# First layer of a two-layer graph attention: the upper branch's two value halves in one matmul of 258 columns

## The diff under test

The two halves of the upper branch now lie side by side in a value row, and one matmul of 258 columns, under the mask read as the first fp8 kind alone, puts their sums into two stretches of the bank. The lower branch keeps its two matmuls of 129 columns into a third stretch. The second half of the lower branch begins at column 393 of a row of 522 columns. ScalarE drains a bank in two copies, one of them undoing the lift; VectorE adds the upper halves and later joins the lower sums in a step of its own, and the steps behind it come one block later. The split of the values, until now one instruction for both branches, becomes two.

```diff
         self.kind_stride = PARTS * self.part_stride
-        self.row_stride = aligned(2 * self.kind_stride)
+        if heads == 1:
+            low_half = aligned(self.part_cols) + self.part_stride
+            self.starts = [0, self.width, aligned(self.part_cols), low_half]
+            self.row_stride = low_half + self.part_stride
+        else:
+            self.row_stride = aligned(2 * self.kind_stride)
...
-        def parts(q, part):
-
-            return (L.values[:, 0, group(q), 0:2 * L.kind_stride]
-                    .rearrange("p t (k q w) -> p k t q w", k=2, q=PARTS)[:, :, :, part, 0:W])
-
-        def bank_sums(i, branch):
-            return banks[i][:, branch * W:(branch + 1) * W]
+        def part(q, branch, half):
+            begin = L.starts[branch * PARTS + half]
+            return L.values[:, 0, group(q), begin:begin + W]
+
+        def above_sums(i, half):
+            return banks[i][:, half * W:(half + 1) * W]
+
+        def below_sums(i):
+            return banks[i][:, 2 * W:3 * W]
...
             def high(q):
                 act.wait_ge(full_ready, q + 1)
-                nc.scalar.activation(parts(q, 0), full[:, :, :, :],
+                nc.scalar.activation(part(q, 0, 0), full[:, 0, :, :], ACT.Copy)
+                nc.scalar.activation(part(q, 1, 0), full[:, 1, :, :],
                                      ACT.Copy).then_inc(high_ready, 1)
 
             def lift(q):
                 act.wait_ge(rest_ready, q + 1)
-                nc.scalar.activation(parts(q, 1), rest[:, :, :, :], ACT.Copy,
+                nc.scalar.activation(part(q, 0, 1), rest[:, 0, :, :], ACT.Copy, scale=FINE_LIFT)
+                nc.scalar.activation(part(q, 1, 1), rest[:, 1, :, :], ACT.Copy,
                                      scale=FINE_LIFT).then_inc(split_ready, 1)
 
             def take_low(p):
+                if p:
+                    act.wait_ge(y_ready, p)
                 for i in range(IT):
                     if i < IT - 1:
                         act.wait_ge(bank_done, p * (IT - 1) + i + 1)
                     else:
                         act.wait_ge(block_used, (p + 1) * nb)
-                    nc.scalar.activation(low[:, i, :], bank_sums(i, 1), ACT.Copy,
+                    nc.scalar.activation(total[:, i, :], above_sums(i, 1), ACT.Copy,
+                                         scale=1.0 / FINE_LIFT)
+                    nc.scalar.activation(low[:, i, :], below_sums(i), ACT.Copy,
                                          scale=L.factors[:, 0, p * IT + i, 0, 1:2]
                                          ).then_inc(low_out, 1)
...
-                nc.vector.tensor_tensor(rest[:, :, :, :], full[:, :, :, :], parts(q, 0),
+                nc.vector.tensor_tensor(rest[:, 0, :, :], full[:, 0, :, :], part(q, 0, 0),
+                                        ALU.subtract)
+                nc.vector.tensor_tensor(rest[:, 1, :, :], full[:, 1, :, :], part(q, 1, 0),
                                         ALU.subtract).then_inc(rest_ready, 1)
...
                 for i in range(IT):
                     dve.wait_ge(low_out, p * IT + i + 1)
-                    nc.vector.scalar_tensor_tensor(total[:, i, :], bank_sums(i, 0),
-                                                   L.factors[:, 0, p * IT + i, 0, 0:1],
-                                                   low[:, i, :], ALU.mult,
-                                                   ALU.add).then_inc(bank_out, 1)
+                    nc.vector.tensor_tensor(total[:, i, :], above_sums(i, 0), total[:, i, :],
+                                            ALU.add).then_inc(bank_out, 1)
+
+            def join(p):
+                dve.wait_ge(bank_out, (p + 1) * IT)
+                for i in range(IT):
+                    last = nc.vector.scalar_tensor_tensor(total[:, i, :], total[:, i, :],
+                                                          L.factors[:, 0, p * IT + i, 0, 0:1],
+                                                          low[:, i, :], ALU.mult, ALU.add)
+                link(last)
 
             def add_lone(p, begin, end):
                 if begin == 0:
-                    dve.wait_ge(bank_out, (p + 1) * IT)
                     link(nc.vector.tensor_scalar(lone[:, :], total[:, :, d], 0.0, None,
                                                  ALU.is_equal))
                 for i in range(begin, end):
...
             def finish_step(p, c):
                 half = IT // 2
-                if c in (2, 3):
-                    add_lone(p, (c - 2) * half, (c - 1) * half)
-                elif c in (4, 5):
-                    add_residual(p, (c - 4) * half, (c - 3) * half)
-                elif c in (6, 7):
-                    row_moments(p, (c - 6) * half, (c - 5) * half)
-                elif c in (9, 10):
-                    normalise(p, (c - 9) * half, (c - 8) * half)
+                if c == 2:
+                    join(p)
+                elif c in (3, 4):
+                    add_lone(p, (c - 3) * half, (c - 2) * half)
+                elif c in (5, 6):
+                    add_residual(p, (c - 5) * half, (c - 4) * half)
+                elif c in (7, 8):
+                    row_moments(p, (c - 7) * half, (c - 6) * half)
+                elif c in (10, 11):
+                    normalise(p, (c - 10) * half, (c - 9) * half)
...
-                        for branch, m in enumerate((pos, other)):
-                            for part, kind in enumerate((FP8_FINE, FP8_WIDE)):
-                                column = branch * L.kind_stride + part * L.part_stride
-                                last = nc.tensor.matmul(
-                                    bank_sums(i, branch), m[:, at:at + P].bitcast(kind),
-                                    L.values[:, 0, j, column:column + W],
-                                    start=begin and branch == 0 and part == 0,
-                                    stop=end and part == 1, skip_group_check=True)
+                        tile = L.values[:, 0, j, :]
+                        nc.tensor.matmul(banks[i][:, 0:2 * W], pos[:, at:at + P].bitcast(FP8_FINE),
+                                         tile[:, 0:2 * W], start=begin, stop=end,
+                                         skip_group_check=True)
+                        for half, kind in enumerate((FP8_FINE, FP8_WIDE)):
+                            column = L.starts[PARTS + half]
+                            last = nc.tensor.matmul(
+                                below_sums(i), other[:, at:at + P].bitcast(kind),
+                                tile[:, column:column + W], start=False,
+                                stop=end and half == 1, skip_group_check=True)
```

More of the change, by code:

```diff
@@ L89, in __init__ @@
         per_layer = lambda L: L.sweeps * L.sweep_heads * tiles
-        self.values = sb("values", [P, tiles * first.row_stride], FP16)
+        row = max(first.row_stride, heads.sweeps * heads.row_stride)
+        self.values = sb("values", [P, tiles * row], FP16)
         self.slots = [sb(f"slots{i}", [P, JB * first.slab], I32) for i in range(ADJS)]
@@ L98, in __init__ @@
                  for s, k in (("t_neg", 1), ("factors", 2), ("wgt", 2))]
-        first.place(self.values[:, :], *[b[:, :] for b in small], tiles)
+        first.place(self.values[:, 0:tiles * first.row_stride], *[b[:, :] for b in small], tiles)
         n = per_layer(heads)
-        heads.place(self.values[:, :], self.spare[:, 0:n], self.spare[:, n:3 * n],
+        heads.place(self.values[:, 0:tiles * heads.sweeps * heads.row_stride], self.spare[:, 0:n], self.spare[:, n:3 * n],
                     self.spare[:, 3 * n:5 * n], tiles)
```

## What the kernel has to compute

```python
# layer 0: x 8192x128, adj 8192x8192 (about 0.8% ones, with the diagonal)
Wh = X @ Ws
e = leaky_relu(Wh @ a[:d] + (Wh @ a[d:]).T, negative_slope=0.2)
attn = softmax(where(A > 0, e, -9e15), axis=1)
x = layernorm(x + attn @ Wh)
# layer 1: four heads of 32 columns, h = x @ W.T
alpha = softmax(where(adj == 0, -inf, leaky_relu(e_src[:, None] + e_dst[None, :], 0.2)), axis=1)
x = layernorm(x + einsum('ijh,jhd->ihd', alpha, h))
```

## The kernel as it stood

| what | value |
|---|---|
| time, median of 3 | 2434.01 us (2433.87 to 2440.65) |
| profiled execution | 2440.04 us, its span 2438.3 us |
| mean granted TensorE clock | 0.986 |
| TensorE matmul busy | 2322.8 us (95%), 49481 instructions |
| VectorE, ScalarE busy | 2203.1 us (90%), 2177.8 us (89%) |
| DMA | 663.07 MB, mean 272 GB/s |
| first layer's matmuls (L840) | 2 x 8192, 129 columns each |
| second layer's matmuls | L1330 12288 of 66 columns, L1333 12288 of 132; L1323 and L1326 4096 each of 66 |
| share of the chain that ended last | PE 73% (L840 33%), ACT 15%, DVE 4% |

### Profiler output for the unedited kernel

One profiled execution on the slowest core, in us unless ns is written; L12 is line 12 of the kernel. 1 busy time (PEld: TensorE's weight loads), 2 busy tenths in 40 slices (PEclk: granted clock), 3 DMA queues, 4 the chain that ended last, 5 costly groups with the idle time before them and its releaser, 6 DMA issues.

```text
span 2438.3 us, 104845 instructions
## 1 busy us (share of the span) xinstructions
PE 2322.8 (95%) x49481; PEld 2310.9 (95%) x49481; DVE 2203.1 (90%) x2167; ACT 2177.8 (89%) x1623; POOL 39.0 (2%) x23
## 2 busy tenths in 40 slices
PE   5999999999999999679999999999999999999996
PEld 5899999999999999579999999999999999999996
DVE  7999898988888888588999999999999999899987
ACT  6998888888888888399999999999999999999984
POOL 0000000000000000000000000000000000000001
PEclk8999999999999999989999999999999999999998
DMA  6899999999999999345777677776777776676664
GB/s 259 333 376 379 378 386 368 390 367 387 372 377 378 377 381 357 111 157 178 230 225 226 199 234 227 214 225 217 224 219 228 219 219 217 217 236 232 213 208 138
DMA packets 367711, 663.07 MB, mean 272 GB/s; under 512 B 63472, under 2 KB 326448, under 8 KB 347824
## 3 DMA queue, kind: packets, MB, share of 16 engines
q1 hardware_dynamic: 367280, 656.37, 76.5%
HBM read 577.51 MB, written 78.81 MB: 269 GB/s over the span
## 4 chain that ended last, share of the span: by engine, by line
PE 73%; ACT 15%; DVE 4%; issue 4%; DMA 1%; POOL 0%; POOLq 0%; SPq 0%; DVEq 0%; ACTq 0%
PE l_banks L840 33%; PE l_bank L1333 20%; PE l_bank L1330 11%; ACT slots L1100 10%; PE l_bank L1323 4%; PE l_bank L1326 4%; ACT l_mask L539 3%; DVE slots L1176 1%; DVE slots L1185 1%; ACT l_edge L548 1%; PE l_banks L881 1%; ACT values L559 1%; DVE slots L630 1%; DMA slots<-edge_bytes 1%; ACT values L1111 0%
## 5 line engine op out<-in xcount | busy, mean ns | idle before, releaser
L1330 PE MATMUL l_bank<-values,slots 128*128 128x66 f16 x12288 | 1096.2, 192 | 27.8 <-DVE slots L1185 15.5
L1330 PEld LDWEIGHTS l_bank<-values,slots 128*128 128x128 fp8e4 x12288 | 1082.9, 98 | 31.3 <-DVE slots L1185 15.7
L1333 PE MATMUL l_bank<-values,slots 128*128 128x132 f16 x12288 | 1098.8, 221 | 5.8 <-issue 5.7
L1333 PEld LDWEIGHTS l_bank<-values,slots 128*128 128x128 fp8e4 x12288 | 1086.0, 97 | 6.8 <-issue 6.3
L840 PE MATMUL l_banks<-values,l_mask 128*128 128x129 f16 x8192 | 931.0, 220 | 21.9 <-DVE l_neg L663 21.3
L840 PE MATMUL l_banks<-values,l_neg 128*128 128x129 f16 x8192 | 930.8, 220 | 0.0
L1185 DVE SCALAR_TENSOR_TENSOR slots<-slots 128x2048 int32<-128x2048 int32 x256 | 586.0, 2289 | 78.0 <-ACT slots L1100 36.4
L840 PEld LDWEIGHTS l_banks<-values,l_mask 128*128 128x128 fp8e3 (+1 forms) x8192 | 633.2, 98 | 24.5 <-DVE l_neg L663 23.8
L1100 ACT ACTIVATE slots<-rows,spare 128x2048 int8<-128x2048 f32 x330 | 629.9, 1989 | 14.1 <-PE l_bank L1333 11.9
L539 ACT ACTIVATE l_mask<-rows,first_t_neg 128x1024 int8<-128x1024 f32 x512 | 546.1, 1138 | 106.7 <-PE l_banks L840 106.6
L1100 ACT ACTIVATE slots<-l_s_rows,spare 128x2048 int8<-128x2048 f32 x330 | 631.4, 1992 | 10.0 <-PE l_bank L1333 9.0
(11 more groups left out here) (113 smaller groups left out, 929.7 us busy)
## 6 DMA issues: line engine op xcount, KB each, us to landing
slots<-adj SPq DMA_DIRECT2D x128, 2048.0 KB, 11.2
slots<-edge_bytes SPq DMA_DIRECT2D x512, 512.0 KB, 4.8
edge_bytes<-l_next_edge SPq DMA_DIRECT2D x128, 512.0 KB, 5.8
rows<-score_rows SPq DMA_DIRECT2D x8, 1024.0 KB, 8.5
l_s_rows<-score_rows SPq DMA_DIRECT2D x8, 1024.0 KB, 8.5
project_feat_t<-x_t SPq DMA_DIRECT2D x8, 512.0 KB, 6.8
rows<-score_rows SPq DMA_DIRECT2D x8, 512.0 KB, 11.2
l_x_sb<-x SPq DMA_DIRECT2D x8, 512.0 KB, 10.6
```

The source lines that it names most:

```text
L1330: nc.tensor.matmul(banks[b][:, below_at:below_at + C], lhs(edges), below, start=begin and within == 0, stop=False, skip_group_check=True)
L1333: last = nc.tensor.matmul(banks[b][:, below_at:above_at + C], lhs(pos), both, start=False, stop=end, skip_group_check=True)
```

## Forecast, written ahead of the run

The prediction took TensorE to set the pace in the steady first layer. From 2434 us it took 13 us for removed matmuls and added 6 us for drains, join and split copies: 2427 us, range 2420 to 2436.

## On the chip

Run time stayed within half a per cent, down by 0.45%.

The changed kernel takes 2425.83 us (median of six runs, 2422.35 to 2427.32) against 2435.15 us for the kernel before on the same chip. The ratio is 0.9955, with a 95% interval of 0.9944 to 0.9966: faster by about 0.45%, 9 to 11 us. The forecast was 2427 us.

A forecast was written before the change was run, and what follows sets the result against it.

The forecast's parts named there:

- TensorE sets the pace in the steady first layer: First layer, 500 to 640 us: TensorE busy all 140 us, 2475 matmuls 56.6 ns apart, ScalarE waiting for it.
- a matmul's price beyond its columns: First layer: columns stay at 516, one matmul and weight load of four goes; each worth 2.8 to 3.6 ns.
- nearly all 4096 removed matmuls lie on the path: Whole first layer: 4096 matmuls fall away, saving 12 to 15 us, nearly all of it on the path.
- 13 us forecast for the merge: First layer's upper branch: the gain from removing 4096 matmuls, 12 to 15 us, about 13.
- the last drain and the joining step cost about 4 us: After the last pass: nothing hides the second copy and joining multiply-add, so about 4 us are lost.
- TensorE's 13.5 us of waits for VectorE: After the last pass: TensorE's existing 13.5 us wait for VectorE, cited in putting the added work there at about 4 us.
- the drains between the passes cost about 1 us: Between passes: ScalarE's second copy and VectorE's join, 2.2 us a pass each, mostly hidden; about 1 us lost in total.
- the split copies about 1 us: Opening of the kernel: splitting the values by two copies adds 1 us.
- The strongest counter-case: Transfers fill 0.97 of DMA time, so blocks cannot come 1.3% closer; gain lost, with drains and unaligned columns about 2440 us.
- a loss through unaligned columns of the lower branch: Lower branch: unaligned columns, together with the drains, leave about 2440 us once the gain is lost; no separate size given.

## Looking back

### Why the prediction was right, and the two terms that it mis-sized

The main cause of the measured gain is that one matmul of 258 columns takes 8 cycles less than two of 129: the group of matmuls for one bank and tile, four before and three after, fell from 226.7 to 223.3 ns and the block of 32 groups from 7.253 to 7.146 us, in a stretch where TensorE has no idle time. With the four matmuls put back and all the other work of the change kept (value halves 136 columns apart, as before), the block was 7.253 us again and the kernel took 2435.0 us, a ratio of 0.9996 (0.9984 to 1.0009) to the kernel before, where the full change stands at 0.9955 (0.9944 to 0.9966). In that run's trace the projection's last matmuls began 11.1 us later than in the changed kernel's.

- **That TensorE sets the pace in the steady first layer, and the worth of the change is a matmul's price beyond its columns: right.** The forecast was 2.8 to 3.6 ns for each matmul removed; in the steady blocks it was 3.3 ns (107 ns a block by 32). What that price is made of came from two runs that changed column counts: with the 258 columns cut into 128 and 130 the block was 7.227 us (542 cycles a group), and with the lower matmuls widened from 129 to 136 columns it was 7.307 us (548 cycles). Both fit a price of 6 cycles for each matmul at widths from 128 to 258 columns, with 129 charged as 130, as long as the columns begin at multiples of eight. So of the 8 cycles saved, 6 are the matmul that fell away and 2 are the odd columns of two halves that became one even number. Whether the 6 cycles belong to the matmul or to the weight load that goes with it stays open, as every matmul of these runs has a load of its own. The Trainium skill (TensorE: Matmul & The Clock Gate, section "Wait — 56ns, not 53.3ns?") puts the fixed price of a matmul at about 2.5 ns at the higher clock, which is about 6 cycles of the array or 3 of a stage at half its clock. These runs agree, with 6 cycles, or 2.5 ns, for even widths.
- **That nearly all 4096 removed matmuls lie on the path: wrong.** ScalarE and not TensorE sets the pace of the first of the eight passes, in which the values are also split: two blocks took 16.09 us there before and 16.17 us after, so 512 of the removed matmuls bought nothing. The stretch of TensorE's chain behind it, seven passes, shrank from 812.6 to 801.6 us, by 10.9 us with the drains between the passes in it. Of the 13 us forecast for the merge, 11.1 came.
- **That the last drain and the joining step cost about 4 us, since nothing hides them: wrong.** The joining step stood on the chain with 2.1 us, but from the last bank's drain to the projection's last matmuls it was 36.4 us against 37.0 us before. VectorE's maximum there waits for ScalarE's copies; its idle time fell from 15.0 to 12.2 us, which made room for the join. With the four matmuls put back and the new drains kept it was 12.2 us too, and the stretch took 36.5 us. The forecast read TensorE's 13.5 us of waits for VectorE as a sign that VectorE had no time left, and did not look at whom VectorE itself waited for.
- **That the drains between the passes cost about 1 us and the split copies about 1 us: right, if somewhat high.** TensorE's waits in the blocks went from 3.1 to 4.0 us in all, and the second pass began 0.85 us later; with the four matmuls put back the second pass began 0.6 us later than in the kernel before, and its seven passes took 0.4 us more.
- **The strongest counter-case, that transfers at a 0.97 share forbid closer blocks: it did not come.** The blocks came 1.5% closer at the same share, with 384 GB/s for 377. Its other half, a loss through unaligned columns of the lower branch, rested on a misreading: both lower halves begin at multiples of eight columns. That a first column can cost time is true all the same: with the upper halves cut apart at column 129 or 130 a group took 4 cycles more.

The forecast sum was 13 us won and 6 lost, so 7; the trace of the run with the four matmuls put back, held against those of the two kernels, shows 11.1 won and 0.5 lost, so 10.6. That it came near the measured 9 to 11 us is in part luck, for two errors work against each other: the gain was put 2 us too high and the losses 5.5 us too high.

### What to carry to other kernels

Where TensorE streams without a gap, the time of a stretch is the sum over its matmuls of columns plus a fixed price (here 6 cycles, and an odd width paid for one column more, with first columns at multiples of eight), so joining two matmuls that share their weights is worth that price times their number, but only in the passes that TensorE sets; find those in the chain of waits before multiplying. Whether extra work behind a wait costs anything is read from what the waiting engine's own releaser waits for: 2 us of join fitted into VectorE's idle time. And if halves are laid side by side, they have to be read as one: cut again at column 129 they cost more than when they stood 136 columns apart.

### What the hardware showed that had not been expected

A group of four matmuls took 4 cycles more where one of them reads its moving columns from column 129 or 130 of the fp16 value row, and not from column 128 or 136. With the upper halves side by side and read as 129 and 129 the group took 548 cycles (7.309 us a block, kernel 2441.5 us) where the same widths 136 columns apart took 544 (7.253 us, 2435.0 us), though the sums went to the same columns of the bank; cut as 130 and 128 it took 546 where 542 would have gone with its widths. The starts of single matmuls show where the time lies: the one that begins at column 129 took 60.8 ns to the next start, and the other three 55.8 to 55.9 ns each, less than the 56.7 ns of each of the four when they begin at multiples of eight. What in TensorE makes the difference is not shown. Which multiple the first column must keep was not tried further than this. The Trainium skill (SBUF — State Buffer, section "Operand start alignment") asks that an operand start at a multiple of its element size. Every start tried here is such a multiple, and two of them still cost TensorE time.

Weight loads hid behind the matmuls, all but what the fixed price may hold of them: each of these matmuls brings its own load of 128 columns, 98 ns long in the trace, and yet the matmuls of 129 columns followed each other at 56.7 ns. The same page on TensorE (the Trainium skill, TensorE: Matmul & The Clock Gate, section "Back-to-back issue gap") gives about 81 ns for such pairs at 128 columns; here the measurement is lower, and it decides.
